# ScalarE in place of VectorE for the copies of turned probabilities in batch 1, with new step orders in both batches

**Trace summary.** How to read it: one execution, slowest core, us unless ns; L and a number is a source line. 1 busy time by engine, 2 the same in 40 slices (tenths; PEclk the granted TensorE clock), 3 DMA queues, 4 the chain that set the end, 5 groups by cost and what they waited for, 6 DMA issues and landing times.

```text
span 819.0 us, 16047 instructions
## 1 busy us (share of the span) xinstructions
PE 728.0 (89%) x4790; PEld 580.3 (71%) x4791; DVE 484.7 (59%) x1522; ACT 243.3 (30%) x772; POOL 270.8 (33%) x329
## 2 busy tenths in 40 slices
PE   0969989987898999999997789999999998999996
PEld 0558777774568777788783577777777776888884
DVE  6445666663256776777752834444444465777775
ACT  0035554443015445544440122222222240000000
POOL 5222333331222232232311599907300033222221
PEclk9989999998799999999998999999999998999998
DMA  9450111210033010103005427635233313222232
GB/s 339 151 182 16 40 39 39 65 41 26 32 107 104 15 42 26 40 29 128 27 26 176 149 90 214 221 102 180 102 102 102 102 52 103 72 82 77 90 96 71
DMA packets 39489, 75.73 MB, mean 92 GB/s; under 512 B 7632, under 2 KB 13776, under 8 KB 38928
## 3 DMA queue, kind: packets, MB, share of 16 engines
q1 hardware_dynamic: 26688, 40.27, 15.2%
q0 software_dynamic: 7568, 25.43, 9.6%
q10 hardware_dynamic: 5184, 9.44, 3.1%
HBM read 48.65 MB, written 26.48 MB: 92 GB/s over the span
## 4 chain that ended last, share of the span: by engine, by line
PE 69%; DVE 13%; issue 6%; ACT 6%; DMA 2%; POOL 1%; SPq 1%; DVEq 0%; ACTq 0%; POOLq 0%
PE s_ps L907 13%; PE s_ps L943 10%; PE o_ps L839 9%; PE m_ps L777 5%; PE o_ps L960 5%; PE s_ps L770 4%; PE p_ps L829 4%; PE m_ps L927 4%; PE o_ps L927 3%; ACT probs L1005 3%; PE s_ps L801 3%; PE m_ps L705 2%; PE m_ps L813 2%; PE p_ps L705 2%; PE s_ps L705 1%
## 5 line engine op out<-in xcount | busy, mean ns | idle before, releaser
L839 PE MATMUL o_ps<-bias_v,p_sb 128*128 128x96 f32 (+2 forms) x768 | 104.8, 283 | 2.4 <-DVE p_sb L1215 1.2
L907 PE MATMUL s_ps<-big_r,q_r 128*128 x432 | 103.4, 395 | 1.2 <-DVE q_r L1378 1.2
L839 PEld LDWEIGHTS o_ps<-bias_v,p_sb 128*128 128x128 f32 x768 | 97.5, 199 | 6.9 <-DVE p_sb L1215 3.2
L1005 ACT ACTIVATE probs<-probs,neg_max 128x128 f32<-128x128 f32 (+1 forms) x192 | 81.5, 428 | 51.3 <-DVE neg_max L1211 51.2
L907 PEld LDWEIGHTS s_ps<-big_r,q_r 128*128 128x128 f32 x432 | 79.8, 188 | 23.4 <-issue 7.5
L943 PE MATMUL s_ps<-big_r,q_r 128*128 128x512 f32 x336 | 83.4, 406 | 2.6 <-DVE big_r L1307 1.9
L943 PEld LDWEIGHTS s_ps<-big_r,q_r 128*128 128x128 f32 x336 | 64.4, 195 | 17.0 <-DVE big_r L1307 2.7
L1009 ACT COPY p_sb<-p_ps 128x512 f32<-128x512 f32 x64 | 37.3, 583 | 125.3 <-PE p_ps L829 124.2
L636 POOL DMA_INDIRECT expert_in<-h_sb,slot_u x32 | 32.8, 1026 | 118.3 <-DVE slot_u L1263 112.5
L777 PE MATMUL m_ps<-big,o_t 128*128 128x512 f32 x128 | 66.5, 659 | 2.3 <-ACT o_t L996 2.3
L770 PE MATMUL s_ps<-x_t,big 128*128 128x128 f32 x512 | 62.7, 279 | 1.5 <-ACT x_t L993 1.4
(11 more groups left out here) (215 smaller groups left out, 1345.2 us busy)
## 6 DMA issues: line engine op xcount, KB each, us to landing
expert_out<-probs ACTq DMA_DIRECT2D x36, 256.0 KB, 2.0
big<-in_L_ffn_routed_w_dram SPq DMA_DIRECT2D x12, 512.0 KB, 7.3
big<-in_L_ffn_routed_w_dram POOLq DMA_DIRECT2D x12, 512.0 KB, 5.7
x_sb<-expert_in SPq DMA_DIRECT2D x19, 256.0 KB, 2.6
xn<-expert_in SPq DMA_DIRECT2D x19, 256.0 KB, 2.9
x_sb<-in_x_dram SPq DMA_DIRECT2D x17, 256.0 KB, 2.6
big<-in_mask_BxSxS_bk_dram SPq DMA_DIRECT2D x4, 1024.0 KB, 8.9
out_dram<-acc SPq DMA_DIRECT2D x16, 256.0 KB, 2.0
```

What stands on the lines that cost most here:

```text
L839: ins = nc.tensor.matmul(o_ps[:, h * DH:h * DH + cols], p_sb[n % 2][:, k * P:(k + 1) * P], vals[width][:, tile_k * D + h * DH:tile_k * D + ...
L907: ins = nc.tensor.matmul(bank[k], row_part[k][i][:, c * P:(c + 1) * P], big_r[:, ds(at[k] + (ring_at[j] + c * 2 * F), 2 * F)], start=c == ...
L1005: nc.scalar.activation(p, p, ACT.Exp, bias=neg_max[:, h:h + 1], scale=-1.0, accum_out=row_sum[:, h:h + 1]).then_inc(exp_ok, 1)
```

**Old kernel.**

| what | value |
|---|---|
| time, median of three runs (lowest to highest) | 815.42 us (814.51 to 816.83) |
| profiled execution: its own time, span from first to last instruction | 820.73 us, 819.0 us |
| mean granted TensorE clock over the span | 0.968 |
| busy: TensorE matmul, VectorE, ScalarE, GpSimd | 728.0, 484.7, 243.3, 270.8 us |
| copies `p_sb<-p_ps` by ScalarE (L1009), x64 | median 585 ns |
| copies `p_sb<-p_ps` by VectorE (L1215), x32 | median 690 ns |
| one turn of the loop, ONE (from `scores` at 113.76 us to `scores` at 132.66 us) | 18.9 us |
| one turn of the loop, TWO (from `x_turn` at 321.82 us to `x_turn` at 346.42 us) | 24.6 us |

**Reference program.**

```python
B, TQ, TK, D, H = 2, 1024, 2048, 512, 16     # 16 heads of 32
# attention, per batch
Q = layernorm(x) @ Wq.T + bq;  K = ctx @ Wk.T + bk;  V = ctx @ Wv.T + bv
A = softmax(where(mask, -inf, Q K^T / sqrt(32)))          # per head
x = x + (A V) @ Wo.T + bo
# feed-forward
h = layernorm(x)
logits = h @ router_w + router_b; the two best of 8 experts, gates = softmax of the two
x = x + sum_k gates_k * expert_k(h) + shared_0(h) + shared_1(h)
# expert(h) = (silu(h @ w1) * (h @ w3)) @ w2, inner width 256
```

**Patch.** In TWO, ScalarE now makes the copies of all 8 chunks, and VectorE none. The orders of the steps change as well. In TWO, `old h_turn` comes before `next exp 0`, and `next p_turn 2` moves from behind `next max 5` to ahead of `new o_proj 0`. In ONE, `new o_norm` (VectorE scales the attention output) moves from behind `old rank` to right behind `new pv 3`, and `after q_cast 0` (VectorE writes the queries of the tile after) moves from the place behind `next sums` to right behind `after q_proj 3`.

```diff
     ONE: """next scores 0, start clock 12, new pv 0, new p_turn 2, old o_add, next max 0, new pv 1, new p_turn 3, old h_norm,
-            old h_turn, next max 1, next max 2, new pv 2, next exp 0, next max 3, old router, new pv 3, after x_turn,
-            next p_turn 0, next exp 1, after q_proj 0, old rank, new o_norm, after q_proj 1, next exp 2, new o_turn, after q_proj 2,
-            after q_proj 3, next exp 3, next p_turn 1, after mask, next sums, after q_cast 0,
+            old h_turn, next max 1, next max 2, new pv 2, next exp 0, next max 3, old router, new pv 3, new o_norm, after x_turn,
+            next p_turn 0, next exp 1, after q_proj 0, old rank, after q_proj 1, next exp 2, new o_turn, after q_proj 2,
+            after q_proj 3, after q_cast 0, next exp 3, next p_turn 1, after mask, next sums,
             new o_proj 0, new o_proj 1, new o_proj 2, new o_proj 3, last o_add, last h_norm, last clock 12""",
-    TWO: """next scores 0, start clock 12, new pv 4, next max 0, new p_turn 6, next max 1, next exp 0, old h_turn, new pv 5,
+    TWO: """next scores 0, start clock 12, new pv 4, next max 0, new p_turn 6, next max 1, old h_turn, next exp 0, new pv 5,
             next exp 1, next max 2, next max 3, old router, new p_turn 7, new pv 6, next exp 2, new pv 7, next exp 3, new o_norm,
-            old rank, next scores 1, next p_turn 0, next p_turn 1, new o_turn, next max 4, next exp 4, next pv 0, new o_proj 0,
-            new o_proj 1, next max 5, next p_turn 2, next exp 5, next pv 1, next max 6, next max 7, next exp 6, after x_turn,
+            old rank, next scores 1, next p_turn 0, next p_turn 1, new o_turn, next max 4, next exp 4, next pv 0, next p_turn 2,
+            new o_proj 0, new o_proj 1, next max 5, next exp 5, next pv 1, next max 6, next max 7, next exp 6, after x_turn,
             new o_proj 2, new o_proj 3, next exp 7, new o_add, next p_turn 3, next pv 2, after q_proj 0, after q_proj 1, next sums,
             new h_norm, after mask, after q_proj 2, after q_proj 3, after q_cast 0, next pv 3, next p_turn 4, next p_turn 5,
             after q_cast 1, last clock 12""",
...
 # ScalarE
-                    if step == "p_turn" and (n % 2 or width is ONE):
+                    if step == "p_turn" and (n % 2 or width is not WIDE):
                         act.wait_ge(p_turned, TURNED * t + width.turned * (n + 1))
                         nc.scalar.copy(p_sb[n % 2][:], p_ps[n % 2][:]).then_inc(p_ok[n % 2], width.turned)
...
 # VectorE
-                    if step == "p_turn" and n % 2 == 0 and width is not ONE:
+                    if step == "p_turn" and n % 2 == 0 and width is WIDE:
                         dve.wait_ge(p_turned, TURNED * t + width.turned * (n + 1))
                         nc.vector.tensor_copy(p_sb[0][:], p_ps[0][:]).then_inc(p_ok[0], width.turned)
```

**Estimate beforehand.** TensorE was taken to bound both attention stages; waits of 12.6 us in batch 1 and 13.5 in batch 0 gave at most 26 us, less about a third, so about 18 us gained: 797 us, between 788 and 808.

**Outcome.** The kernel now needs 3.2% less time.

The changed kernel takes 790.60 us (median of four runs, 789.69 to 791.79); the kernel before took 816.12 us (median of four runs, 814.51 to 820.91). The medians are 25.5 us apart; the ratio is 0.9679, with a 95% interval of 0.9635 to 0.9722. Some executions of a kernel take about 1% longer at a lower mean clock; the ratios and intervals leave these out, so that they are not quite the quotients of the medians beside them.

The account below looks back on a forecast made before the run.

Parts of the forecast that it names:

- TensorE's waits are what counts, not VectorE's busy time: Both attention stages: TensorE bounds them (batch 1: busy 23.19 of 25 us), so the change is worth what it takes from TensorE's waits.
- these four waits of TensorE: Waits per turn expected to go: x_turn 1.4 and router 0.4 us in batch 1, o_turn 1.06 and scores 0.87 in batch 0.
- a third of the gain would come back: Attention: about a third of the 26 us returns as shorter waits elsewhere, ScalarE queueing copies, h_t and exponentials; gain about 18 us.
- 1.9 us a turn for batch 0: Batch 0: o_turn's wait for o_norm and the scores' wait for q_cast go, 13.5 us over 7 turns.
- 1.8 for batch 1: Batch 1: x_turn's wait for the maxima and the router's for h_t go, 12.6 us over about 7 turns.
- o_norm's move: Batch 0: o_norm put ahead of rank removes o_turn's wait, 7.4 us in 7 turns, 1.06 us each.
- q_cast's: Batch 0: q_cast put ahead of the sums removes the scores' wait, 5.2 us in 6, 0.87 us each.
- The rival of the prediction: Half of batch 1's 172 us at clock 0.80 instead of 1.00 costs 21.5 us, ending at 819 us; slower given 0.05.

**Why the prediction was right in its direction and mechanism, and which of its terms were off.**

**The main cause.** The change made the kernel 25.5 us faster (816.12 to 790.60 us) because TensorE, which bounds attention in both batches, stopped waiting for operations that stood too far back in the queues of VectorE and ScalarE. Four such waits counted: in batch 1 that of x_turn (the transposes of the next tile's x) for VectorE's maxima and that of the router for ScalarE's copy `h_t`, in batch 0 that of o_turn (the transposes of the attention output) for o_norm and that of the scores for q_cast. A turn of the loop fell from 18.90 to 17.36 us in batch 0 and from 24.59 to 22.35 us in batch 1; seven turns each of these lengths are 26.5 us. From 300 to 380 us, in batch 1, TensorE went from 74.51 to 80.00 us busy. With the new order of batch 0 alone, batch 0's turn took 17.35 us and batch 1's stayed at 24.59, so the rest is batch 1's own.

**Right: TensorE's waits are what counts, not VectorE's busy time.** The prediction took the sum from these four waits of TensorE, and in the loop all four went; o_turn alone still waits, 0.9 us in all of its 7.4, in the last tiles. The advice of the Trainium skill, Perfetto Trace Analysis, section "Optimization Strategies", is the same: where the matmul engine idles, optimize the engines that hold it up. The trace agrees: in 80 us of batch 1 TensorE's recorded idle time went from 5.49 us to none, and the kernel became faster, although ScalarE became busier, from 36.90 to 47.92 us.

**Wrong: a third of the gain would come back.** The prediction found 26 us of waits and took off 8 us for new waits, since ScalarE would make copies, h_t and exponentials in one queue; that is why it said 797 us. ScalarE's queue gave almost nothing back: the only matmul in batch 1 that still waited for it did so once, for 0.3 us. Without the discount the sum would have been 789 us. What came back was in batch 0, and from elsewhere: h_turn (the transposes of the normalized h) waits about 0.3 us a turn for VectorE's h_norm.

**Mis-sized both ways: the two batches.** The prediction had 1.9 us a turn for batch 0 and 1.8 for batch 1; measured were 1.54 and 2.24. That the sum of 26 us and the 26.5 us of the measured turns lie so close is therefore luck in part: the one batch was 2.5 us too high, the other 3.1 too low. For o_turn the prediction divided 7.4 us by 7 waits. Two of the seven, of 1.69 us each, lie in the last two tiles, behind the last scores; in the turns of the loop it was 0.8 us a turn (view of waits, 75 to 170 us of the kernel before):

```profile
PE s_ps L801 <- DVE q_r L1199: 4.1, 5, 0.9
PE m_ps L705 <- DVE o_h L1227: 4.0, 5, 0.8
```

In batch 1 more was to be had than the waits showed. TensorE idled 5.49 of 80 us, which is 1.69 of a turn's 24.59; the other 0.55 us came off time that the profile had counted as busy. Part of it can be seen on the chain of work (view of the critical chain, which counts a piece from the end of the one before), where x_turn, four small matmuls, took 0.66 us behind a wait, before:

```profile
321.82 0.66 PE s_ps L705 x4
...
346.42 0.66 PE s_ps L705 x4
```

and 0.44 us after, when it follows on other matmuls (what the remaining 0.3 us of the 0.55 are was not traced):

```profile
326.28 0.44 PE s_ps L705 x4
...
348.63 0.44 PE s_ps L705 x4
```

**Not seen: the two moves in batch 0 do not add up.** The prediction priced o_norm's move at 1.06 us a turn and q_cast's at 0.87, each by its own wait. Alone, o_norm's move made the turn 18.45 us (0.45 less), as the scores then waited 1.5 us for q_cast instead of 0.9; q_cast's alone made it 19.02 (0.1 more); together they made it 17.36. With q_cast moved alone, VectorE's cast fell beside a GpSimd addition of 1.26 us and took 2.21 us instead of 0.43, so that the sums and h_norm behind it came late for h_turn. With that addition behind the mask bias, so that it began 2.68 us after q_cast's first operation instead of 1.46, the cast took 0.60 us and the turn 18.02, which shows the hold to be the cause: without it q_cast's move alone is worth 0.88 us a turn, as priced. In the whole change, where o_norm has moved too, q_cast's first operation begins 3.1 us ahead of the addition, so that q_cast is done before it, and the hold falls on the last operation of the sums, for which TensorE waits only the 0.3 us at h_turn:

```profile
121.73 0.43 DVE L1197 CAST q_r<-q_buf 128x512 fp32r<-128x512 f32 x1
...
123.57 1.80 DVE L1223 TENSOR_TENSOR norm<-norm,seen 128x16 f32<-128x16 f32 x1
124.06 1.26 POOL L623 TENSOR_TENSOR acc<-x_sb,bo_row 128x512 f32 x1
```

**The copies are not the whole of it.** In batch 1 ScalarE's copies alone brought the turn from 24.59 to 23.36 us, the order alone, with VectorE still copying, to 23.03, both to 22.35. The copies alone doubled the router's wait, from 0.4 to 0.9 us, since h_t then stood behind one copy more; as that was the only wait of a matmul left from 300 to 380 us, it is most likely h_turn's place ahead of the exponentials that makes the move of the copies pay in full, but the two moves within batch 1's order were not run apart.

**The rival of the prediction hardly came.** It was a lower clock in batch 1, which would have eaten the gain; the granted clock there was 1.00 throughout before, and after too but for 250 to 260 us (0.73 and 0.93), where one turn gained 0.4 us instead of 2.2. In batch 0 the clock fell to 1.2 GHz in two turns of the profile before and in none between 70 and 170 us of the profile after. With the copies alone, which leave batch 0's order as it was, no turn there that begins behind 75 us ran below full clock, and from first to last scores it took 128.61 us, against 131.72 before and 116.53 after: 12.1 of batch 0's 15.2 us belong to the order and about 3 to the clock of that execution. Nor is the clock the main part of the 25.5 us: five executions of the kernel before, taken beside the experiments, that had the mean granted clock of the changed kernel (0.973 or 0.974, against 0.973 to 0.975) took 812.81 to 815.42 us, 21 to 26 us more. How much of the 25.5 us it is exactly stays open.

**What to carry to other kernels.**

Count the waits of the engine that bounds the stage, and look in the in-order queue of the engine it waits for: a step that could run earlier but stands behind something that is itself waiting can cost the whole wait each turn. Price it by the waits of a steady turn, not by an average that takes in the first and last ones. Take a discount only for a new wait that can be named. Where two moves touch one queue, follow what each operation meets at its new time, a GpSimd operation above all; their gains may not add up.

**What the runs showed of the hardware.**

Some of VectorE's operations that fall beside GpSimd's addition of two SBUF tiles (128x512 f32, 1.26 us) end only when it does, or up to 0.3 us later. In batch 0 an operation with two inputs of 128x16 elements took 1.66 to 1.81 us instead of 0.17, and a cast of 128x512 took 2.20 to 2.23 us with q_cast moved alone and 1.70 to 1.72 with o_norm moved alone, instead of 0.43. Not every operation is held: with q_cast moved alone, one that reads a PSUM tile (the sum of the queries and their bias) began at 217.53 us, beside the addition of 217.40 to 218.66 us, and took its usual 0.69 us.

The Trainium skill, SBUF — State Buffer, section "SBUF: two separate sides", says that VectorE and GpSimd share a port pair as an exclusive lock, which the one that starts first has for its whole instruction while the other blocks; of VectorE's operations it names those with two SBUF inputs and those in a 2-port mode. This case's trace agrees in that the operation with two SBUF inputs waits for the addition and the one with an input in PSUM does not; whether the cast ran in such a mode no trace here shows. On who goes first it does not agree by the recorded starts: the cast of 2.21 us began 0.66 us ahead of the addition, while GpSimd was at smaller operations, and the operation of 128x16 elements 0.36 to 0.5 us ahead of it, and both were held. Why the cast did not get in between the smaller operations there, and got through in 0.60 us when the addition came later, was not settled.
